# Gate times silu in one piece of 512 tokens in place of two halves of 256

**Profile.** One profiled execution on the slowest core, in us unless ns is written; L12 is line 12 of the kernel. 1 busy time (PEld: TensorE's weight loads), 2 busy tenths in 40 slices (PEclk: granted clock), 3 DMA queues, 4 the chain that ended last, 5 costly groups with the idle time before them and its releaser, 6 DMA issues.

```text
span 2604.7 us, 56067 instructions
## 1 busy us (share of the span) xinstructions
PE 2549.8 (98%) x17912; PEld 2396.1 (92%) x17912; DVE 1975.7 (76%) x3235; ACT 1538.1 (59%) x2892; POOL 316.2 (12%) x388
## 2 busy tenths in 40 slices
PE   6999999999999999999999999999999999999998
PEld 4899999999999999999999999999999999999998
DVE  5888888888888888888778888877888874544555
ACT  3566566666666665666666666666666654443454
POOL 3333323332333322000000000000000000000000
PEclk9999999999999999999999999999999999999999
DMA  6877777777777776555555555555555564433454
GB/s 221 271 246 257 253 265 264 239 253 265 260 256 259 252 257 232 208 198 198 189 193 191 200 207 200 187 191 195 199 206 204 184 206 132 124 121 121 145 173 149
DMA packets 270442, 545.08 MB, mean 209 GB/s; under 512 B 66096, under 2 KB 71344, under 8 KB 270256
## 3 DMA queue, kind: packets, MB, share of 16 engines
q1 hardware_dynamic: 251808, 476.98, 54.8%
q0 software_dynamic: 18432, 67.12, 7.2%
q10 hardware_dynamic: 144, 0.28, 0.0%
HBM read 472.95 MB, written 71.30 MB: 209 GB/s over the span
## 4 chain that ended last, share of the span: by engine, by line
PE 90%; DVE 4%; issue 2%; ACT 1%; DMA 1%; SPq 1%; DVEq 0%; ACTq 0%
PE y_ps L581 9%; PE y_ps L583 9%; PE y_ps L582 9%; PE up_ps L581 7%; PE up_ps L583 7%; PE up_ps L582 7%; PE gate_ps L582 6%; PE gate_ps L581 6%; PE gate_ps L583 6%; PE pair_ps L581 6%; PE pair_ps L583 6%; PE pair_ps L582 6%; PE o_ps L581 2%; PE o_ps L583 2%; PE o_ps L582 2%
## 5 line engine op out<-in xcount | busy, mean ns | idle before, releaser
L1148 DVE TENSOR_TENSOR w_lo<-w_raw,w_hi 128x1792 fp32r<-128x1792 f32 (+1 forms) x281 | 514.0, 1829 | 156.0 <-ACT w_hi L821 151.9
L821 ACT ACTIVATE w_hi<-w_raw 128x1792 fp32r<-128x1792 f32 (+1 forms) x281 | 428.6, 1525 | 41.2 <-DMA w_bias<-we_dram 40.8
L581 PE MATMUL y_ps<-hid_hi,d_hi 128*128 128x512 f32 (+2 forms) x1120 | 423.5, 378 | 6.6 <-DVE hid_lo L1148 6.5
L583 PE MATMUL y_ps<-hid_hi,d_lo 128*128 128x512 f32 (+2 forms) x1120 | 421.0, 376 | 0.0
L582 PE MATMUL y_ps<-hid_lo,d_hi 128*128 128x512 f32 (+2 forms) x1120 | 420.5, 375 | 0.0
L581 PE MATMUL up_ps<-x_hi,w_hi 128*128 128x256 f32 (+2 forms) x1328 | 383.9, 289 | 15.6 <-DVE x_lo L1148 12.5
L583 PE MATMUL up_ps<-x_hi,w_lo 128*128 128x256 f32 (+2 forms) x1328 | 382.9, 288 | 0.0
L582 PE MATMUL up_ps<-x_lo,w_hi 128*128 128x256 f32 (+2 forms) x1328 | 382.6, 288 | 0.0
L581 PE MATMUL gate_ps<-x_hi,w_hi 128*128 128x256 f32 (+2 forms) x1120 | 325.3, 290 | 0.8 <-DVE gate L1405 0.8
L582 PE MATMUL gate_ps<-x_lo,w_hi 128*128 128x256 f32 (+2 forms) x1120 | 324.4, 290 | 0.0
L583 PE MATMUL gate_ps<-x_hi,w_lo 128*128 128x256 f32 (+2 forms) x1120 | 324.1, 289 | 0.0
(11 more groups left out here) (209 smaller groups left out, 6060.5 us busy)
## 6 DMA issues: line engine op xcount, KB each, us to landing
w_raw<-we_dram SPq DMA_DIRECT2D x433, 256.0 KB, 2.9
w_raw<-sums SPq DMA_DIRECT2D x208, 512.0 KB, 3.7
w_raw<-we_dram SPq DMA_DIRECT2D x208, 384.0 KB, 4.2
x_raw<-xt_dram SPq DMA_DIRECT2D x132, 256.5 KB
made<-we_dram POOLq DMA_DIRECT2D x64, 512.0 KB, 5.5
sums<-made POOLq DMA_DIRECT2D x64, 512.0 KB, 6.4
out<-late SPq DMA_DIRECT2D x128, 256.0 KB, 2.4
w_hi<-layer SPq DMA_DIRECT2D x105, 256.0 KB, 4.2
```

What stands on the lines that cost most here:

```text
L581: nc.tensor.matmul(ps, left_hi, right_hi, start=start, stop=False, skip_group_check=more)
L583: return nc.tensor.matmul(ps, left_lo, right_hi, start=False, stop=stop, skip_group_check=more)
L821: nc.scalar.activation(out, raw, ACT.Copy).then_inc(done, 1)
L1148: nc.vector.tensor_tensor(out, raw, hi, ALU.subtract).then_inc(done, 1)
```

**Starting point.**

| | before |
|---|---|
| time, median of 3 | 2606.38 us |
| profiled execution, its own time | 2606.53 us |
| its span | 2604.7 us |
| TensorE matmul busy | 2549.8 us (98%), 17912 instructions |
| TensorE weight load busy | 2396.1 us (92%) |
| VectorE busy | 1975.7 us (76%), 3235 instructions |
| ScalarE busy | 1538.1 us (59%), 2892 instructions |
| GpSimd busy | 316.2 us (12%) |
| granted TensorE clock, mean | 0.999 |
| TensorE's share of the chain that ended last | 90% |

**Computes.**

```python
# x: (128 batches, 128 tokens, 512); each batch uses the weights of one of 8 experts
expert = argmax(cond_8, -1)
up     = einsum('bsd,bhd->bsh', x, W_up[expert]) + b_up[expert][:, None]
gate   = einsum('bsd,bhd->bsh', x, W_gate[expert]) + b_gate[expert][:, None]
hidden = silu(up) * gate                                   # H = 1024
x = x + einsum('bsh,bdh->bsd', hidden, W_down[expert]) + b_down[expert][:, None]
# second layer, with 8 low-rank terms of rank 16
out  = einsum('btc,oc->bto', x, W_base) + b_base
h    = einsum('btc,erc->bter', x, As)
lora = einsum('bter,eor,be->bto', h, Bs, cond_8)
x = x + out + lora * 2.0
```

**Patch.** The second half of the product (tokens 256 to 511) is no longer multiplied, rounded and split by itself. VectorE waits for both halves of silu and multiplies the 512 columns in one instruction; ScalarE rounds them in one, after the copy `one` and no longer around it; VectorE makes the low part in one. The two silu activations stay halves, and three semaphores go. `split_hid` is the function that the other tiles already used.

```diff
@@ ScalarE
-            def split_hid2(t, j):
-                act.wait_ge(hid2_f_ok, NJ * (t - 1) + j + 1)
-                high(hid_hi[:, j % 2, HALF:N], gate[:, j % 2, HALF:N], hid2_hi_ok)
-            def split_hid1(t, j):
-                act.wait_ge(hid_f_ok, NJ * t + j + 1)
-                high(hid_hi[:, j % 2, 0:HALF], gate[:, j % 2, 0:HALF], hid_hi_ok)
...
-                    if before is not None:
-                        split_hid2(t, before)
                     act.wait_ge(gate1_ok, r)
                     act.wait_ge(prod1_ok, r + 1)
                     nc.scalar.activation(one[:, :], chain[:, 0:HALF], ACT.Identity, bias=bias_m).then_inc(one_ok, 1)
                     if before is not None:
-                        split_hid1(t, before)
+                        split_hid(t, G, before)
...
-                    nc.scalar.activation(silu[:, j % 2, HALF:N], up2[:, :], ACT.Silu,
-                                         bias=w_bias[:, j, 0:1]).then_inc(silu2_ok, 1)
+                    nc.scalar.activation(silu[:, j % 2, HALF:N], up2[:, :], ACT.Silu, bias=w_bias[:, j, 0:1])
@@ VectorE
-            def split_hid_halves(t, j):
-                r = NJ * (t - 1) + j
-                dve.wait_ge(hid2_hi_ok, r + 1)
-                nc.vector.tensor_tensor(hid_lo[:, j % 2, HALF:N], gate[:, j % 2, HALF:N], hid_hi[:, j % 2, HALF:N],
-                                        ALU.subtract)
-                dve.wait_ge(hid_hi_ok, NJ * t + j + 1)
-                low(hid_lo[:, j % 2, 0:HALF], gate[:, j % 2, 0:HALF], hid_hi[:, j % 2, 0:HALF], hid_ok)
...
-                        split_hid_halves(t, before)
+                        split_hid(t, G, before)
...
-                    dve.wait_ge(silu2_ok, NJ * k + j + 1)
+                    dve.wait_ge(silu_ok, NJ * t + j + 1)
                     dve.wait_ge(gate2_ok, r + 1)
-                    nc.vector.tensor_tensor(gate[:, j % 2, HALF:N], gate[:, j % 2, HALF:N], silu[:, j % 2, HALF:N],
-                                            ALU.mult).then_inc(hid2_f_ok, 1)
-                    dve.wait_ge(silu_ok, NJ * t + j + 1)
-                    dve.wait_ge(gate1_ok, r + 1)
-                    nc.vector.tensor_tensor(gate[:, j % 2, 0:HALF], gate[:, j % 2, 0:HALF], silu[:, j % 2, 0:HALF],
+                    nc.vector.tensor_tensor(gate[:, j % 2, :], gate[:, j % 2, :], silu[:, j % 2, :],
                                             ALU.mult).then_inc(hid_f_ok, 1)
```

More of the change, by code:

```diff
@@ L200, in build @@
         silu_ok, hid_f_ok, hid_hi_ok, hid_ok = sem("silu_ok"), sem("hid_f_ok"), sem("hid_hi_ok"), sem("hid_ok")
-        silu2_ok, hid2_f_ok, hid2_hi_ok = sem("silu2_ok"), sem("hid2_f_ok"), sem("hid2_hi_ok")
         y_f_ok, yt_ok = sem("y_f_ok"), sem("yt_ok")
```

**Estimate beforehand.** TensorE was taken to bound the stage of 26 whole tiles; standing 0.65 us longer once per tile gives 26 x 0.65 = 17 us, with small terms either way. Forecast 2622 us, range 2612 to 2632 us.

**Outcome.** Change in run time: +1.5%.

The changed kernel takes 2643.38 us (median of 5 runs, 2641.28 to 2646.52) against 2605.34 us for the kernel before in the same comparison: ratio 1.0149, 95% interval 1.0136 to 1.0161. It is 38 us slower, outside the forecast's range (2612 to 2632 us) and more than twice as far from the kernel before as the forecast had it (16 us).

The account below looks back on a forecast made before the run.

Parts of the forecast that it names:

- Direction and the first place: Low-rank product, fourth slice of each tile: y_lo starts 0.65 us later, TensorE stands that long, 17 us; slower by over 0.2%: 82%.
- in most slices this is hidden, the down product comes a slice later: Down product, most slices: the delay costs nothing, as the product using the hidden values comes a slice later.
- The small terms: Beside the 17 us: a later w_lo may add a little, the `one` copy may save one or two us.
- may add a little: A later w_lo: may add a little time, no figure given.
- may save one or two: The copy `one` on ScalarE, no longer queued behind a rounding: may save one or two us.
- The way to the other side: VectorE behind, early: shorter work ends hid_lo waits (6.5 us), y_lo delay absorbed, about 2600 us; faster by over 0.2%: 6%.

**Why the prediction was wrong.**

Two values matter here: hid_lo, the low part of the hidden values, which the down product reads, and y_lo, the low part of the first layer's output, which the low-rank product (o_ps) reads in the fourth step of a tile. VectorE makes y_lo right behind hid_lo.

**Direction and the first place: right.** It said that the halves overlapped, that a whole piece puts multiply, rounding and subtraction one behind the other, and that y_lo would start 0.65 us later. In one tile it starts 2.51 us after the last silu in place of 1.85, so 0.66 later. It said that TensorE would lose 0.65 us at the low-rank product of each of 26 tiles, 17 us; the first matmul of that product falls back 16.9 us over 25 tiles. With two of the y_lo operations put ahead of hid_lo, the changed kernel took 2621.07 us in place of 2643.38.

**The step that failed: "in most slices this is hidden, the down product comes a slice later".** The prediction gave no spare time for it, and its sum put the step at nothing. TensorE takes a 256-column matmul every 0.117 us, so the four block products between silu's step and the down product last under 3 us. In the kernel before, hid_lo ended 0.69 us ahead of the down product (1225.70 and 1226.39). The delay of 0.65 us and the handover use up that: in the changed kernel it ends at 1247.36, TensorE could have started at 1247.37 and starts at 1247.41, and the next matmul follows 0.11 us later than it did. In four steps of each tile this costs some 0.15 us or more, 19.8 us over 25 tiles, which is the part that the sum lacked: 16.9 and 19.8 are 36.7 of the 37.5 us that TensorE falls back over these tiles; the other losses and gains nearly cancel. With the down product one chunk later from the fifth step on, which takes three of the four steps out, the changed kernel took 2629.19 us in place of 2643.38.

**The small terms.** A later w_lo "may add a little": the block products of the second layer, where w_lo delays the sum that the last block waits for, lost 4.0 us. The copy `one`, no longer queued behind a rounding, "may save one or two": the block products on x gained 8.5 us, but this was no net gain. With the order alone changed (the copy ahead of both roundings, everything in halves) the kernel took 2617.89 us: 6.5 us left those blocks, 8.1 us came up at the down product, and the low-rank product lost 8.5 us.

**The way to the other side,** shorter work for VectorE where it is behind, did not come true. VectorE was 65 us less busy and the waits for hid_lo went up, from 6.5 to 15.2 us, as the values are made later, not sooner. The Trainium skill ("Perfetto Trace Analysis", section "Optimizing Scalar/DVE Operations") has both sides: larger operations can help where the engine is saturated, and where ScalarE or VectorE aren't but leave bubbles on another engine, smaller ones may finish the work sooner. This case is the second one: VectorE was 76% busy before, 72% after, and the bubbles are on TensorE.

**The main cause of the 38 us.** hid_lo and y_lo are ready about 0.65 us later after the last silu, and TensorE, full before, waits for them at two places: the low-rank product (18.0 us more over 25 tiles) and the first down product of a step (24.0 us more). Against these 42 us stand 8.5 us gained at other blocks, and 4.0 more are lost at the second layer. The run with both places reordered, and the multiply, rounding and low part whole, took 2608.08 us, a ratio to the kernel before of 1.0010 (1.0000 to 1.0020). The gains of the two reorderings, 22.3 and 14.2 us alone, added up, which a bound by the loop as a whole would not do. So the loss is made at these two places. That the time comes out so near the one before is in part chance: the low-rank product then lost 5.6 us less than before the change, and the down product 6.1 us more.

Three parts of the change make the delay. y_lo's start after the silu, and the kernel's time:

```
                                                   chain    time
kernel before                                       1.85   2605.3 to 2606.4
copy `one` ahead of both half roundings, only       2.20   2617.9
  the same, and the multiply whole                  2.36   2623.7
  the same, and rounding and low part whole         2.51   2643.4 (the changed kernel)
changed kernel with the multiply in halves          2.34   2627.4
```

The chain is the distance from the start of the last silu to the start of y_lo in a fourth step, in us; over 26 tiles its median is within 0.01 us of these figures. The last 0.15 us cost 20 us, the first 0.35 only 12: the last bit is what uses up the spare 0.69 us in front of the down product. The line of the down product is 18.9 us ahead of this bit and 34.7 behind it. For the same reason no part has a price of its own. The multiply is worth 6 us when it is joined second and 16 us when it is joined last.

**What to carry to other kernels.**

Joining two halves saves instructions, but it takes the overlap away: the first half can no longer be worked on while the second is made. On a chain through two engines whose result a third, full engine wants, count from the last input to the last output, and not busy time. Then measure the spare time at every reader of the result (end of the producer against start of the reader, in start distances of the full engine, not in matmul durations); a reader that is "a step later" can be 0.7 us away. If the joined form is wanted, move what doesn't need it ahead of it and let the reader begin with older work: here this brought 35 of 38 us back.

**What the runs showed of the hardware.**

A value that comes about 0.04 us late costs TensorE about 0.15 us. Where the down product's operand was there in time, its weight load started at 1226.27, one matmul spacing (0.12 us) ahead of the matmul; where TensorE had to wait, weight load and matmul both have 1247.41, and the next matmul follows at 0.34 in place of 0.23 us. So it is in all 25 tiles: in the third, seventh and ninth steps the weight load starts 0.11 us ahead of its matmul in the kernel before and within 0.002 us of it in the changed kernel, and the two matmuls are 0.05 and 0.10 us further behind (medians). The Trainium skill ("TensorE: Matmul & The Clock Gate", section "Step-by-step: what each phase is for") says that TensorE pulls weight loads ahead of the matmuls that are still running (where the row groups don't conflict, or the load goes to the background weight buffer), so that the next weights load meanwhile. By that rule, the trace agrees with a wait that takes this lead away for one pair; no run here tries the load by itself.

Such small losses can hide in a profile. The list of waits names 39.1 us for o_ps and y_ps together after and 12.9 before, so 26 us more, where the start distances at the same two give 42.0 us more, over 25 tiles alone; TensorE's busy time rose by 15 us for the same matmuls. The granted clock was 0.999 before and 1.0 after and has no part in it.
